# Preparing part of the second expert layer beside the last attention tiles, and packing shared gate and up into one product

**Profiler page.** The page is one execution under the profiler, slowest core; times in us unless marked ns, Lnnn a source line. Parts: engine busy times, 40 slices in busy tenths (PEclk is TensorE's granted clock), DMA queues, the critical chain, the costliest instruction groups (busy, mean ns, idle before and its releaser), DMA issues. The chain is left out here.

```text
span 1149.7 us, 26606 instructions
## 1 busy us (share of the span) xinstructions
PE 1075.0 (94%) x8594; PEld 882.4 (77%) x8594; DVE 977.9 (85%) x1896; ACT 686.1 (60%) x1773; POOL 579.1 (50%) x953
## 2 busy tenths in 40 slices
PE   5899999999877989999999999999869999999998
PEld 4788888888654678787887878887757888888886
DVE  7799999999877897998989898753186999999997
ACT  5555555555555675746666766777755555555554
POOL 4233434333127777976667788788442233332321
PEclk9999999999977899999999999999969999999999
DMA  2567676777502101010111111210005777767773
GB/s 59 106 143 157 138 160 139 155 148 148 109 24 68 41 20 60 23 43 23 42 42 37 34 33 42 60 43 7 1 19 106 153 151 148 152 141 157 138 160 86
DMA packets 83161, 101.09 MB, mean 88 GB/s; under 512 B 57281, under 2 KB 70785, under 8 KB 75137
## 3 DMA queue, kind: packets, MB, share of 16 engines
q1 hardware_dynamic: 82016, 99.41, 39.6%
q10 hardware_dynamic: 1056, 0.52, 0.2%
HBM read 97.40 MB, written 2.51 MB: 87 GB/s over the span
## 5 line engine op out<-in xcount | busy, mean ns | idle before, releaser
L364 ACT ACTIVATE silu_f<-bank 128x512 f32<-128x512 f32 x264 | 158.0, 598 | 242.8 <-PE bank L537 242.6
L254 POOL CAST whi_f<-raw_f 128x256 fp32r<-128x256 f32 (+1 forms) x132 | 80.2, 608 | 360.8 <-issue 264.3
L535 PE MATMUL bank<-xhi_f,whi_f 128*128 128x512 f32 x528 | 209.9, 397 | 6.5 <-DVE act_f L455 5.2
L537 PE MATMUL bank<-xhi_f,wlo_f 128*128 128x512 f32 x528 | 209.5, 397 | 0.0
L536 PE MATMUL bank<-xlo_f,whi_f 128*128 128x512 f32 x528 | 208.3, 395 | 0.0
L470 DVE TENSOR_TENSOR act_f<-gated_f,mask_f 128x512 f32<-128x512 f32 x256 | 184.4, 720 | 17.6 <-DVE gated_f L458 5.9
L475 DVE TENSOR_TENSOR alo_f<-act_f,ahi_f 128x512 fp32r<-128x512 f32 x264 | 195.2, 739 | 0.4
L458 DVE TENSOR_TENSOR gated_f<-silu_f,bank 128x512 f32<-128x512 f32 x256 | 174.7, 682 | 16.2 <-PE bank L537 11.9
L373 ACT ACTIVATE ahi_f<-act_f 128x512 fp32r<-128x512 f32 x264 | 165.1, 625 | 12.9 <-DVE act_f L455 6.6
L1391 PE MATMUL bank<-ctab,hot 128*128 128x128 f16 x2048 | 127.8, 220 | 9.4 <-DVE G L1292 7.9
L916 POOL TENSOR_TENSOR tmp<-G,trig 128x128 f32<-128x128 f32 x240 | 132.2, 580 | 4.1 <-DVE G L1292 3.9
(11 more groups left out here) (189 smaller groups left out, 1961.0 us busy)
## 6 DMA issues: line engine op xcount, KB each, us to landing
mask_f<-mask_dram_f SPq DMA_DIRECT2D x124, 512.0 KB, 5.8
idxb<-idx_dram SPq DMA_DIRECT2D x30, 512.0 KB, 3.8
raw_f<-n_ffn_expert_gate_k_dram SPq DMA_DIRECT2D x64, 64.0 KB, 5.9
raw_f<-in_ffn_expert_up_k_dram SPq DMA_DIRECT2D x64, 64.0 KB, 5.7
raw_f<-n_ffn_expert_down_k_dram SPq DMA_DIRECT2D x64, 64.0 KB, 5.3
cwin<-cpad SPq DMA_DIRECT2D x80, 16.0 KB, 2.1
mask_dram_f<-weightT_f SPq DMA_DIRECT2D x4, 256.0 KB, 3.0
out_dram<-xs SPq DMA_DIRECT2D x4, 256.0 KB, 2.7
```

The costliest lines, as they stand in the source:

```text
L364: act_e.activation(silu[m % 2][:, :], gate_ps[m % 2][:, :], ACT.Silu).then_inc(silu_done, 1)
L535: pe.matmul(out, whi[slot][:, i, :], hi, start=first, stop=False)
L537: return pe.matmul(out, wlo[slot][:, i, :], hi, start=False, stop=last)
```

**Timings so far.**

- median of 3 runs: 1152.0 us (1151.51 to 1154.67)
- the profiled execution: 1151.6 us, span 1149.7 us
- PE (TensorE) busy: 1075.0 us, 94%
- DVE (VectorE) busy: 977.9 us, 85%
- ACT (ScalarE) busy: 686.1 us, 60%
- POOL (GpSimd) busy: 579.1 us, 50%

**Task.**

```python
x = x + 0.5 * ffn(layernorm(x))          # x: (2, 1024, 128)
x = x + attention(layernorm(x))          # 96 selected keys a query, 8 heads
x = x + 0.5 * ffn(layernorm(x))          # same weights as the first

def ffn(h):                              # E, K = 64, 8; inner width 64
    affinity = sigmoid(h @ router_w)
    top_scores, top_idx = top_k(affinity, K)
    top_w = top_scores / (top_scores.sum(-1) + 1e-9)
    router_mask = scatter(top_w, top_idx)            # (b, s, e)
    shared = (silu(h @ shared_gate_w) * (h @ shared_up_w)) @ shared_down_w
    expert_act = silu(h @ gate[e]) * (h @ up[e])     # every expert, every token
    routed = sum_e (expert_act * router_mask[e]) @ down[e]
    return shared + routed
```

**Patch.** Three of f2's four chunks are taken into attention. Which chunk comes at which place is given by `CHUNKS = (0, 3, 1, 2)`, so that the tokens of the last attention tiles are in the one chunk that is left. In attention's stage 12 (`NT - 4`) the first six weight loads are issued and DVE makes the statistics of two chunks; in stage 13 the third statistics, the square root on ACT with a table switch there and back, the split of two weight slots on POOL; in stage 14 the normalization, transposes and logits, their copies on ACT, an exponential in place of the sigmoid, the low halves on POOL and the choice on DVE; in stage 15 the product of choice and affinity, the sums, and a preload of the square root table. Buffers are shared between the phases for it. f2 then handles one chunk's routing, in a new order of steps. In both expert layers shared gate and up stand side by side in one 128-column product, and its down product uses 64 rows.

```diff
+class Ahead:
+    CHUNKS, DONE = (0, 3, 1, 2), 3
...
+    def split(self, pool, slot):
+        pool.wait_ge(self.loaded[slot], 48)
+        for step, part in enumerate((slice(0, 2), slice(2, 3))):
+            pool.tensor_copy(self.whi[slot][:, part, :], self.raw[slot][:, part, :]).then_inc(self.split_done, 1)
+            pool.wait_ge(self.split_done, 4 * slot + 2 * step + 1)
+            pool.tensor_tensor(self.wlo[slot][:, part, :], self.raw[slot][:, part, :],
+                               self.whi[slot][:, part, :].bitcast(F32), ALU.subtract).then_inc(self.split_done, 1)
...
+    def root(self, act):
+        done = self.moments[:, 0:4 * self.DONE, :]
+        act.wait_ge(self.varied, self.DONE)
+        act.activation(done[:, :, 3], done[:, :, 2], ACT.Sqrt).then_inc(self.rooted, 1)
+        act.preload_act_table_set("natural_log_exp_and_others")
...
 # attention, SyncE
+                if i == NT - 4:
+                    ahead.loads(sp)
 # attention, GpSimd
+                    if i == NT - 3 and p in (2, 3):
+                        pool.wait_ge(v_emptied, V_AT[("gather", NT - 4, GROUPS // 4 - 1)] + 1)
+                        ahead.split(pool, p - 2)
+                    if i == NT - 2 and 1 <= p <= Ahead.DONE:
+                        pool.wait_ge(a_emptied, A_AT[("fT", p - 1)] + 1)
+                        ahead.tokens_low(pool, p - 1)
+                    if i == NT - 1 and p < Ahead.DONE:
+                        ahead.keep(pool, p)
 # attention, ScalarE
+                    if i == NT - 3 and p == 4:
+                        ahead.root(act)
+                    if i == NT - 2 and p < Ahead.DONE:
+                        act.wait_ge(a_filled, A_AT[("fT", p)] + 1)
+                        act.activation(ahead.xnT[:, p * 512:(p + 1) * 512], ring(("fT", p))[:, :], ACT.Copy)
+                        act.activation(ahead.xhi[:, p * 512:(p + 1) * 512], ring(("fT", p))[:, :], ACT.Copy
+                                       ).then_inc(a_emptied, 1)
+                    if i == NT - 2 and 1 <= p <= Ahead.DONE:
+                        c = p - 1
+                        four = ring(("fl", c))[:, 0:4 * EXPERTS].rearrange("p (t e) -> p t e", e=EXPERTS)
+                        act.wait_ge(a_filled, A_AT[("fl", c)] + 1)
+                        act.activation(ahead.lg[:, 4 * c:4 * c + 4, :], four, ACT.Copy)
+                        act.activation(ahead.aff(c), four, ACT.Exp, scale=-1.0).then_inc(a_emptied, 1)
+                    if i == NT - 1 and p == 3:
+                        act.preload_act_table_set("sqrt_and_others")
 # attention, VectorE
+                    if i == NT - 4 and p in (2, 3):
+                        c = p - 2
+                        dve.wait_ge(v_emptied, V_AT[("out", i - 1)] + 1)
+                        ln_statistics(dve, link, x, ahead.stats, ahead.moments, c, ahead.varied, Ahead.CHUNKS[c])
+                    if i == NT - 3 and p == 2:
+                        dve.wait_ge(v_emptied, V_AT[("out", i - 1)] + 1)
+                        ln_statistics(dve, link, x, ahead.stats, ahead.moments, 2, ahead.varied, Ahead.CHUNKS[2])
+                    if i == NT - 3 and p == 4:
+                        ahead.reciprocal(dve, link)
+                        ln_subtract(dve, x, ahead.xn, ahead.moments, 0, ahead.normed, Ahead.CHUNKS[0], 0)
+                    if i == NT - 2 and p < 2:
+                        ln_subtract(dve, x, ahead.xn, ahead.moments, p + 1, ahead.normed, Ahead.CHUNKS[p + 1], 0)
+                    if i == NT - 2 and p >= 2:
+                        c = p - 2
+                        dve.wait_ge(a_emptied, A_AT[("fl", c)] + 1)
+                        link(choose_top(dve, link, ahead.lg, ahead.top, ahead.rep, c))
+                    if i == NT - 2 and p == 4:
+                        ahead.affinities(dve, link)
+                    if i == NT - 1 and p == 3:
+                        ahead.add_up(dve, link)
 # attention, TensorE
+                    if i == NT - 2 and p < Ahead.DONE:
+                        ahead.tokens_turned(pe, ra(("fT", p)), p, ident).then_inc(a_filled, 1)
+                    if i == NT - 2 and 1 <= p <= Ahead.DONE:
+                        ahead.logits(pe, ra(("fl", p - 1), ("fT", p - 1)), p - 1).then_inc(a_filled, 1)
 # expert layer, ScalarE, when part is done ahead
+                ln_root(act_e, moments, varied, rooted, done, 0)
+                for c in range(done):
+                    weights_out(c)
+                step(0, 0)
+                transposed(done)
+                step(1, 1)
+                for c in range(done):
+                    mask_out(c)
+                high(0, 0)
+                logits_copied(done)
+                high(1, 1)
+                step(2, 2)
+                affinity(done)
+                step(3, 3)
+                high(2, 2)
+                step(4, 4)
+                high(3, 3)
+                step(5, 5)
+                weights_out(done)
+                high(4, 4)
+                step(6, 6)
+                mask_out(done)
+                high(5, 5)
 # expert layer, TensorE: one product for shared gate and up
             def up_step(slot, c, k, m):
                 cs = slice(c * CHUNK, (c + 1) * CHUNK)
                 static = isinstance(k, int)
-                if not (static and k < 2):
+                if static and k < 4:
+                    if k >= 2:
+                        pe.wait_ge(gated_done, k - 1)
+                    triple(gate_ps[m % 2][:, :], 0, slot, xhi[:, cs], xlo[:, cs], True, True).then_inc(up_done, 1)
+                    return
...
 # expert layer, TensorE, when part is done ahead
+                up_step(0, 0, 0, 0)
+                up_step(0, 1, 1, 1)
+                for c in range(done):
+                    weights_turned(c)
+                turn(done)
+                for c in range(done):
+                    first_mask(c)
+                up_step(0, 2, 2, 2)
+                logits(done)
+                pe.wait_ge(xT_split, 1)
+                up_step(0, 3, 3, 3)
+                pe.wait_ge(mask_made, 1)
+                down_step(0, 0, 0, 0, first=True)
+                pe.wait_ge(mask_made, 2)
+                down_step(0, 1, 1, 1, first=True)
+                up_step(1, 0, 4, 4)
+                pe.wait_ge(mask_made, 3)
+                down_step(0, 2, 2, 2, first=True)
+                up_step(1, 1, 5, 5)
+                weights_turned(done)
+                up_step(1, 2, 6, 6)
+                first_mask(done)
+                up_step(1, 3, 7, 7)
+                pe.wait_ge(mask_made, NC)
+                down_step(0, 3, 3, 3, first=True)
```

More of the change, by code:

```diff
@@ L20, with ln_statistics @@
 LOWEST = -3.0e38
-def ln_statistics(dve, link, x, stats, moments, g, varied):
+def ln_statistics(dve, link, x, stats, moments, g, varied, chunk=None):
+    off = 0 if chunk is None else 4 * chunk - 4 * g
     for t in range(4 * g, 4 * g + 4):
-        last = dve.bn_stats(stats[:, t, :], x[:, t, :])
+        last = dve.bn_stats(stats[:, t, :], x[:, t + off, :])
     link(last)
@@ L83, in awake, with choose_top, ffn_phase @@
                   start=True, stop=True)
-def ffn_phase(nc, tag, x, x_out, w, const, banks, source=None, target=None, setup=None):
+def choose_top(dve, link, lg, top, rep, c):
+    four = slice(4 * c, 4 * c + 4)
+    for t in range(4 * c, 4 * c + 4):
+        last = dve.max(top[:, t, :], lg[:, t, :])
+    link(last)
+    for t in range(4 * c, 4 * c + 4):
+        last = dve.match_replace(rep[:, t, :], top[:, t, :], lg[:, t, :], LOWEST)
+    link(last)
+    return dve.tensor_scalar(rep[:, four, :], rep[:, four, :], LOWEST, None, ALU.is_equal)
+def ffn_phase(nc, tag, x, x_out, w, const, banks, routed, source=None, target=None, setup=None, ahead=None):
     ctx = ExitStack()
@@ L220, in _ @@
                 setup.first_loads(sp)
[L221 removed]
+            if ahead is None:
+                load(1, 1, 0)
             load(2, 0, 2)
@@ L276, in keep @@
                 four = slice(4 * c, 4 * c + 4)
-                pool.wait_ge(affinity_ready, c + 1)
-                pool.wait_ge(replaced, c + 1)
-                pool.tensor_tensor(aff[:, four, :], rep[:, four, :], aff[:, four, :], ALU.mult).then_inc(kept, 1)
+                pool.wait_ge(affinity_ready, c - done + 1)
+                pool.wait_ge(replaced, c - done + 1)
+                pool.tensor_tensor(aff(c), rep[:, four, :], aff(c), ALU.mult).then_inc(kept, 1)
             def divide(c):
                 four = slice(4 * c, 4 * c + 4)
-                pool.wait_ge(sums_ready, c + 1)
-                pool.tensor_tensor(weight[:, four, :], aff[:, four, :],
+                if c >= done:
+                    pool.wait_ge(sums_ready, c - done + 1)
+                pool.tensor_tensor(aff(c), aff(c),
                                    wsum[:, 1, four].unsqueeze(2).broadcast_to([128, 4, EXPERTS]),
                                    ALU.mult).then_inc(weights_ready, 1)
[L289 to L299, removed]
+            if ahead is None:
```

(99 more changed lines are left out.)

294 lines of the change are left out of this document (186 added, 108 removed).

**Effect.** The edit saved 0.5% of the run time.

The changed kernel takes 1146.39 us (median of 5 runs, 1144.97 to 1147.76) beside 1152.28 us (5 runs, 1151.51 to 1154.67) for the kernel before on the same chip: ratio 0.995, 95% interval 0.9938 to 0.9963. It is faster by about 6 us, inside the predicted range, 3 us above the predicted time. The profiled execution took 1144.97 us, its span is 1143.2 us.

What follows compares the result with a forecast made beforehand. The prediction took a chain of dependences, no engine, to bound f2's start, and TensorE everything behind it. Its terms were 1152.0 - 16 - 1.5 + 9 = 1143.5 us, range 1135 to 1152.

Steps and rivals of the forecast that it cites:

- -16: f2's start: taking three chunks' share out of the dependence chain, 40 us before, about 20 after, gains 16 us.
- -1.5: First layer's start: packing the shared product spares two or so triples on the path, a gain of about 1.5 us.
- +9: Attention: work added on ScalarE (about 9 us), TensorE (3 to 4) and POOL (9) overlaps in part; charged 9 us.
- The late masks: f2's start: masks going through memory may hold the fifth pair step for 1 to 3 us.
- VectorE has room: Attention: VectorE can take its added work, while TensorE is full and ScalarE and POOL are busy up to 4.8 of 5 us.
- the strongest case for slower: Attention's additions queue behind each other's waits, costing 22 us, and masks take 3 us of f2's gain: 1159.5 us; slower 0.10.

**Why the time was as predicted, and the reasons were not.**

**The outcome and its main cause.** The kernel went from 1152.3 to 1146.4 us. The main cause is not the work moved or packed but the new places of the buffers in on-chip memory, which came with the sharing of buffers between phases (the semaphore numbers changed with them, and were not tried by themselves). With the old work in the old order and only the changed kernel's buffer layout, the kernel took 1141.4 us beside 1153.1 for the kernel before, 11.7 us less (ratio 0.9904, 0.987 to 0.9937). Packing the shared product then gave back 5.1 us (1146.5), and the work moved beside attention came to nothing (1146.4). The forecast, 1143.5 us from -16, -1.5 and +9, had no term for the layout. That its total was near is luck: the missing gain of 11.7 us and the two costs that it had too small or with the wrong sign nearly cancel.

**The step left out: the pace of the expert loop.** The forecast took the loop over the pairs as unchanged, because its work was. The loop takes 16.32 us for two pair steps instead of 16.70, with TensorE full and its clock at full speed in both, at 226.7 ns from one 512-column product to the next instead of 231.9. Over 32 pairs that is 6 us a layer (estimated: 0.38 / 2 x 32), in both layers. It comes with the layout; which part of it was not found. Putting the weight buffers first, with the tokens 9216 bytes higher, gave 16.64 us, moving masks and activations alone 16.80, and a shift of everything by 64 bytes nothing. The Trainium skill, page "SBUF — State Buffer", section "SBUF: two separate sides", has it that only the port pair shared by VectorE and GpSimd contends, and that TensorE never waits there for another engine. By that rule alone a buffer's place would not touch TensorE's pace in this loop; the runs give pitches of 226.7, 231.1, 231.9 and 233.3 ns with the loop's work the same, and the measurement decides. What the products lose the time to, no run shows; why an address matters stays open.

**f2's start: -16 was right in size.** The forecast shortened the chain from the first statistics to a full TensorE from 40 us to some 20 of ScalarE's queue and waits, and about 19 were measured. From f2's start to the weight request of the fifth pair step it went from 57.7 to 40.9 us, 16.8 less; beside the kernel with the new layout and the packing but nothing moved (59.4) it is 18.5 less. The late masks, given 1 to 3 us, made VectorE wait 3.2 us and TensorE 1.25.

**The price in attention: +9 was half of it.** Attention grew from 495.1 to 513.6 us. Of that 1.3 to 3.4 us are not the moved work's, since it grew by 1.3 with the new layout alone and by 3.4 with layout and packing; the rest, 15 to 17, is. The step that failed was "VectorE has room", drawn from busy shares: 2.5 of 5 us in one stretch and 0.4 in the next. It has room on average, but its instructions run in order. One of the new ones, a reciprocal over three chunks' 768 columns, takes 4.95 us and stands ahead of the maximum of the attention scores, for which ScalarE then waits 5.6 us and TensorE 4.3. The clock granted to TensorE is 0.50 behind that gap (1.2 of 2.4 GHz), and the last stage, 13.2 us before, takes 19.5. Cutting that one instruction to eight columns took the kernel from 1146.4 to 1135.9 us. Filling the gap with 18 products that nobody reads, with the reciprocal in place, took it to 1137.1 us: the last stage was 13.6 us again. So about 5 us of the 10.5 are the wait and 5 to 6 the clock. Another 4.8 us, by the interval between two outputs, lie around the square root between stages 13 and 14, for which VectorE stood 7.9 us because ScalarE, with other work ahead and a table load of 1.28 us, came to it late; TensorE is idle there for 2.4 of 4 us, and its clock is 0.50 behind it. That this wait is what costs the 4.8 us is read from the trace; no run took it away. The added busy time of ScalarE, TensorE and GpSimd, from which the 9 us were made up (with nine copies and exponentials on ScalarE where the diff has twelve), is not what set the price in stage 14: with the reciprocal cut and all of that still there, the stage took 22.5 us beside 22.1 before.

The Trainium skill, page "VectorE: DVE Perf Modes", section "First, the fixed hardware budget", says that a reciprocal is done by iterated divide steps, repeated eight times. No run here shows the steps; what the trace shows is the operation's price, 4.95 us for 768 columns where adding a constant takes 1.71 on the same columns.

**Packing: -1.5 had the wrong sign.** The forecast counted the products saved before f1's loop as time on the path. They lay ahead of a wait for VectorE that ends when it did: with packing put on top of the new layout, TensorE's idle time there went from 2.3 to 4.7 us and the product behind it starts at 31.7 us instead of 31.5, with those behind it 0.43 us apart instead of 0.23. In the changed kernel, with the same 0.43, the clock is at 0.50 right behind that longer gap:

```profile
28.00:32.00 4.00, 0.48 (x1) 0.50 (x2) 2.92 (x9) 0.60 (x1) 2.96 (x5) 0.79 0.00 0
32.00:36.00 4.00, 4.00 (x15) 2.99 (x14) 2.75 (x5) 2.69 (x6) 1.34 (x2) 0.50 0.00 0
```

And the shared down products of 64 rows stand between products of 128 rows; each change of height has two starts 0.31 to 0.34 us apart instead of 0.23. With packing put on top of the layout, the weights of pair step 5 of the first layer are asked for 3.0 us later (1.5 of them are lost by the end of the first masks, behind the gap, and 1.2 at six changes of height), those of the second layer 3.6 us later, and the median is 5.1 us higher. The intervals of the two kernels overlap (0.987 to 0.9937, 0.9919 to 0.9959), but the longest time without packing was 1143.7 us and the shortest with it 1144.4: that packing does not gain is shown, its exact price is not. The first layer came out 2.1 us shorter all the same, because the layout takes 5.0 us from it.

**Was the strongest case for slower wrong?** It gave attention 22 us, by queues in order behind each other's waits. Attention's growth came to 18.5 us, most of it by such waits in a queue, and the forecast's 1.5 us from packing were a loss. The kernel came out faster by the loop's pace, not because the cost was small.

**What to carry to other kernels.**

When work is moved beside another phase, look not for room in busy shares but for the longest single instruction added and what stands behind it in its engine's queue: cut a 5-us operation in pieces and put them where nothing waits, and keep TensorE from idling ahead of a stage that it bounds. Ask of work that is removed whether a wait right behind it would have ended at the same time anyway. And when a diff moves buffers, time the layout alone before crediting the rest: here that run, and one with the packing added, turned a gain of 6 us into one of 11.7 from places, a loss of 5 from packing and nothing from the work moved.

**What was unexpected of the hardware.**

- The place of buffers changes the pace of a loop that TensorE bounds: 16.32, 16.64, 16.70 and 16.80 us for two pair steps, 1141.4 to 1155.9 us for the kernel (1153.1 and 1153.6 for the kernel before beside these two), by layout alone (with semaphore numbers and one shared buffer differing in the fastest).
- An instruction of 4.95 us on VectorE cost 10.5 us, since TensorE, idle for 4.26 us, came back at a granted clock of 0.50 and kept it for the stage that followed. With 18 products of 512 columns in the gap the clock stayed at 1.00, and the time was 9.3 us less. (Both differences are between medians from two chips; beside the kernel before on each, the ratios are 0.985 and 0.986 where the changed kernel has 0.995.)
- Changing between float32 products of 64 and of 128 rows cost about 0.2 us a change (two starts, 0.31 and 0.34 us apart instead of 0.23).
